# The rank-diagonal mask, with the depool weight made earlier, the W_in work at the front of the prologue, and the mask's product behind the low-rank query and key products

**Trace summary.** One profiled execution on the slowest core, in us unless ns is written; L12 is line 12 of the kernel. 1 busy time (PEld: TensorE's weight loads), 2 busy tenths in 40 slices (PEclk: granted clock), 3 DMA queues, 4 the chain that ended last, 5 costly groups with the idle time before them and its releaser, 6 DMA issues.

```text
span 2349.5 us, 48771 instructions
## 1 busy us (share of the span) xinstructions
PE 2253.4 (96%) x16047; PEld 1668.9 (71%) x16047; DVE 1978.8 (84%) x4399; ACT 1325.6 (56%) x2519; POOL 1213.3 (52%) x940
## 2 busy tenths in 40 slices
PE   4499999999999999999999999999999999999997
PEld 2277777777777777777777777777777777777775
DVE  6788888888888888888888888888888888888885
ACT  2256556655555655655655655565565565565563
POOL 2245555555554555555555555555455555555553
PEclk9799999999999999999999999999999999999999
DMA  4232233233233233233223323323323323322320
GB/s 130 32 41 27 42 45 27 40 45 31 36 44 38 30 43 45 25 42 45 26 41 45 27 40 45 31 36 44 39 29 43 45 25 42 45 26 41 45 13 14
DMA packets 45041, 91.10 MB, mean 39 GB/s; under 512 B 9108, under 2 KB 9204, under 8 KB 45016
## 3 DMA queue, kind: packets, MB, share of 16 engines
q1 hardware_dynamic: 39968, 89.20, 30.3%
q10 hardware_dynamic: 5048, 1.59, 0.3%
HBM read 57.22 MB, written 16.78 MB: 31 GB/s over the span
## 4 chain that ended last, share of the span: by engine, by line
PE 81%; DVE 14%; issue 4%; POOL 0%; ACT 0%; DVEq 0%; SPq 0%; DMA 0%; ACTq 0%; POOLq 0%
PE pair_r L726 9%; PE pair_r L728 8%; PE pair_r L727 8%; PE pair_a L741 6%; DVE o L1210 6%; PE pair_a L881 5%; PE pair_o L940 3%; PE pair_o L874 3%; PE pair_r L764 3%; PE pair_r L720 3%; PE pair_o L749 3%; PE pair_o L756 3%; DVE o L1208 3%; PE pair_o L941 3%; PE pair_o L944 3%
## 5 line engine op out<-in xcount | busy, mean ns | idle before, releaser
L436 POOL TENSOR_TENSOR rs_a<-var_a,minus_half 128x2 f32<-128x2 f32 x64 | 45.1, 705 | 440.5 <-DVE var_a L1118 440.5
L457 POOL TENSOR_TENSOR gate_lo<-gate_l,gate_hi 128x512 fp32r<-128x512 f32 x128 | 160.6, 1276 | 184.7 <-ACT gate_hi L591 184.7
L554 ACT CAST xhat_hi<-pair_o 128x512 fp32r<-128x512 f32 x64 | 37.4, 585 | 234.5 <-PE pair_o L720 234.5
L636 ACT ACTIVATE v_e<-pair_r,onehot_rs 128x512 f32<-128x512 f32 x256 | 155.1, 689 | 24.1 <-PE pair_a L881 24.1
L487 POOL TENSOR_TENSOR state<-state,dec 128x1280 f32<-128x1280 f32 x64 | 149.3, 2333 | 2.6 <-DVE state L1279 2.6
L443 POOL TENSOR_TENSOR state<-state,dec_first 128x1280 f32<-128x1280 f32 x64 | 149.3, 2333 | 1.2 <-DVE dec_first L1301 1.2
L465 POOL TENSOR_TENSOR kt<-k,e1m 128x512 f32<-128x512 f32 x64 | 83.8, 1309 | 128.0 <-ACT e1m L616 128.0
L473 POOL TENSOR_TENSOR o<-o,g_silu 128x512 f32<-128x512 f32 x64 | 81.8, 1278 | 118.7 <-ACT q L628 118.7
L483 POOL TENSOR_TENSOR rs<-var,minus_half 128x1 f32<-128x1 f32 x64 | 35.8, 560 | 193.6 <-DVE var L1297 193.6
L578 ACT ACTIVATE gate_l<-gate_l 128x1024 f32<-128x1024 f32 x64 | 68.0, 1062 | 118.8 <-DVE gate_l L1154 118.8
L475 POOL TENSOR_TENSOR o_rs<-o_var,minus_half 128x8 f32<-128x8 f32 x64 | 128.7, 2010 | 6.9
(11 more groups left out here) (403 smaller groups left out, 7905.0 us busy)
## 6 DMA issues: line engine op xcount, KB each, us to landing
ctx<-in_ctx SPq DMA_DIRECT2D x64, 512.0 KB, 3.6
xs<-in_x SPq DMA_DIRECT2D x64, 256.0 KB, 3.7
depool_last<-depool SPq DMA_DIRECT2D x64, 256.0 KB, 11.1
out<-x_late SPq DMA_DIRECT2D x64, 256.0 KB, 2.0
ctx<-in_L_xattn_W_in SPq DMA_DIRECT2D x1, 1024.0 KB, 6.2
q<-in_L_ffn_Wq SPq DMA_DIRECT2D x2, 256.0 KB, 7.5
state<-in_L_ffn_Wo SPq DMA_DIRECT2D x4, 128.0 KB, 9.2
b_in_s<-in_L_xattn_b_in ACTq DMA_DIRECT2D x1, 256.0 KB
```

The costliest lines, as they stand in the source:

```text
L457: g.tensor_tensor(gate_lo[:, z, :], gate_l[:, z, :], gate_hi[:, z, :].bitcast(F32), ALU.subtract).then_inc(s[lo], 1)
L636: last = sc.mul(v_e[:, e, :], bank[3][:, :], onehot_rs[:, e:e + 1])
```

**Timings so far.**

- time, median of 3 runs: 2347.45 us (2346.93 to 2347.69)
- profiled execution, its own time: 2351.21 us
- span of the profile: 2349.5 us
- PE busy: 2253.4 us, 96% of the span
- PE weight load busy: 1668.9 us, 71%
- DVE busy: 1978.8 us, 84%
- ACT busy: 1325.6 us, 56%
- POOL busy: 1213.3 us, 52%
- PE busy in 400 to 1600 us: 1192.40 us of 1200
- DVE busy in 400 to 1600 us: 1029.82 us of 1200
- POOL busy in 400 to 1600 us: 638.83 us of 1200
- granted PE clock in 400 to 1600 us: 1.00

**Computes.**

```python
x = x + xattn(layernorm(x), ctx, lens, W_in, b_in, g_res, g_init)     # depool recurrence over patches
x = x + ffn(layernorm(x), ...)

# ffn, on x [8, 1024, 512], H = 8 heads of 64, 4 experts:
q1, k1, v = x @ Wq * scale, x @ Wk, x @ Wv
q2 = x @ Wqa @ Wqb * scale
k2 = softmax(x @ Wka @ Wkb, axis=-1)          # per head
gk1 = log_sigmoid(x @ Wg1a @ Wg1b + bg1) / 16
gk2 = log_sigmoid(x @ Wg2a @ Wg2b + bg2) / 16
e = softmax(x @ We); _, idx = top_k(e, 1); mask = one_hot(idx, 4)
# every expert is a gated linear attention over its own tokens alone:
q_e, k_e, gk_e = q2 * (e * mask), k2 * (e * mask), gk2 * mask
o = gla(q1, k1, v, gk1) + sum_over_experts(gla(q_e, k_e, v, gk_e))
# gla: S_t = diag(exp(gk_t)) S_(t-1) + k_t^T v_t ; o_t = q_t S_t
o = o * rsqrt(mean(o * o) + eps) * norm_w * silu(x @ Wga @ Wgb)
return o @ Wo
```

**Change tried.** The mask: instead of turning the one-hot of the experts and multiplying it with itself, DVE scales the identity by each token's rank (`rank_diag`), one bf16 product with a matrix of ones spreads the 128 ranks over all rows, and DVE compares them with its own rank while it applies the mask. This product stands behind the low-rank query and key products and writes to bank 7, the bank of the query product. DVE applies the mask after `gate_l`. The depool weight is made before the sums over the experts, and its exponential earlier on ACT. POOL's two multiplications of the state become one, by the product of both decays. In the prologue W_in is turned, scaled and centred at the front, the means of the weights are made between the counts, and POOL takes the twelve `_lo` splits of Wq, Wk and Wv. Several pairs of semaphores are merged into one (left out below).

```diff
@@ -420,6 +420,10 @@
             pool.wait_ge(s["wo_split"], KC)
             g.memset(state[:, :, :, :], 0.0)
             g.memset(depool_last[:, :], 0.0).then_inc(s["zeroed"], 1)
+            for n, (stage, hi, lo) in enumerate(zip(w_stage, (wq_hi, wk_hi, wv_hi), (wq_lo, wk_lo, wv_lo))):
+                for k in range(KC):
+                    pool.wait_ge(s["weights_rounded"], n * KC + k + 2)
+                    g.tensor_tensor(lo[:, k, :], stage[k][:, :], hi[:, k, :].bitcast(F32), ALU.subtract).then_inc(s["weights_split"], 1)
 
             def step(i, u):
                 a, b, c = i, i - 1, i - 2
...
@@ -436,13 +440,6 @@
                     g.tensor_tensor(rs_a[:, :], var_a[:, :], minus_half[:, 0:2], ALU.pow).then_inc(s["a_rs"], 1)
                 if live(b):
                     g.tensor_copy(x1_late[:, pb, :], x1[:, :]).then_inc(s["x1_moved"], 1)
-                if live(c):
-
-                    at(pool, s["dec_kept"], c)
-                    at(pool, s["state_made"], c - 1)
-                    g.tensor_tensor(state[:, :, :, :], state[:, :, :, :],
-                                    dec_first[:, pc, :, :].unsqueeze(3).to_broadcast([P, PAIRS, SLOTS, DK]),
-                                    ALU.mult).then_inc(s["state_first"], 1)
...
@@ -481,12 +478,13 @@
                     g.tensor_tensor(resid[:, :], depool[:, :], xs[:, pa, :], ALU.add).then_inc(s["resid_made"], 1)
                     at(pool, s["x1_var"], a)
                     g.tensor_tensor(rs2[:, pa:pa + 1], var2[:, :], minus_half[:, 0:1], ALU.pow).then_inc(s["x1_rs"], 1)
-                if live(c):
+                if live(b):
 
                     at(pool, s["state_added"], c)
+                    at(pool, s["dec_kept"], b)
                     g.tensor_tensor(state[:, :, :, :], state[:, :, :, :],
-                                    dec[:, pc, 1, :, :].unsqueeze(3).to_broadcast([P, PAIRS, SLOTS, DK]),
-                                    ALU.mult).then_inc(s["state_made"], 1)
+                                    dec_first[:, pb, :, :].unsqueeze(3).to_broadcast([P, PAIRS, SLOTS, DK]),
+                                    ALU.mult).then_inc(s["state_first"], 1)
 
             run(pool, step)
...
@@ -526,6 +524,15 @@
             sc.copy(w_up_hi[0:LORA, 1, :], w_up_rows[0:LORA, 1, :])
             sc.copy(w_up_hi[64:P, 1, :], w_z_rows[64:P, 0, :])
             sc.copy(w_up_lo[64:P, 1, :], w_z_rows[64:P, 1, :]).then_inc(s["weights_rounded"], 1)
+            act.wait_ge(s["w_in_turned"], 1)
+            for k in range(KC):
+                sc.mul(w_in_t[:, k, :], bank[4 + k][:, :], g_res_s[:, k:k + 1]).then_inc(s["w_in_scaled"], 1)
+            for k in range(KC):
+                act.wait_ge(s["wo_scaled"], k + 1)
+                sc.copy(wo_hi[:, k, :], wo_rows[k]).then_inc(s["wo_rounded"], 1)
+            for k in range(KC):
+                act.wait_ge(s["w_in_made"], 1)
+                sc.copy(w_in_hi[:, k, :], w_in_t[:, k, :]).then_inc(s["w_in_scaled"], 1)
             for n, (stage, hi) in enumerate(zip(w_stage, (wq_hi, wk_hi, wv_hi))):
                 for k in range(KC):
                     act.wait_ge(s["centred"], n * KC + k + 1)
...
@@ -534,10 +541,8 @@
             act.wait_ge(s["centred"], 3 * KC + 1)
             sc.copy(low_hi[:, :, 0:2 * P], w_low)
             sc.copy(low_hi[:, :, 2 * P:2 * P + NE], we_s[:, :, :]).then_inc(s["weights_rounded"], 1)
-            for k in range(KC):
-                act.wait_ge(s["wo_scaled"], k + 1)
-                sc.copy(wo_hi[:, k, :], wo_rows[k]).then_inc(s["wo_rounded"], 1)
-            act.wait_ge(s["g_scaled"], 2)
+            act.wait_ge(s["split_made"], 1)
+            act.wait_ge(s["weights_split"], 3 * KC)
 
             def step(i, u):
                 a, b, c = i, i - 1, i - 2
...
@@ -586,6 +591,11 @@
                     at(act, s["facq_made"], b)
                     at(act, s["qt2_made"], b - 1)
                     sc.mul(q2[:, :], bank[6][:, :], fac_q[:, 0:1]).then_inc(s["q2_copied"], 1)
+                if live(a):
+                    at(act, s["dist_pos"], a)
+                    at(act, s["dep_made"], a - 1)
+                    sc.activation(decay_w[:, :], dist_p[:, :], ACT.Exp, scale=LN_A).then_inc(s["decay_made"], 1)
+                if live(b):
                     at(act, s["l_made"], b)
                     at(act, s["dec_made"], b - 1)
                     sc.copy(gate_hi[:, 0, :], gate_l[:, 0, :]).then_inc(s["l_hi1_made"], 1)
...
@@ -680,20 +684,31 @@
             pe.wait_ge(s["lens_turned"], 2)
             mm(bank[1][:, 0:NCOL], triu[:, :], lens_t, start=True, stop=True)
             mm(bank[2][:, 0:NCOL], ones, lens_t, start=True, stop=True).then_inc(s["sums_made"], 1)
+            pe.wait_ge(s["w_in_in"], 16)
+            for k in range(KC):
+                for m in range(KC):
+                    last = te.transpose(bank[4 + k][:, m * P:(m + 1) * P], w_in_rows[:, m, k * P:(k + 1) * P], ident[:, :])
+            last.then_inc(s["w_in_turned"], 1)
+            for k in range(KC):
+                pe.wait_ge(s["w_in_scaled"], k + 1)
+                last = mm(bank[0][:, :], mean_of, w_in_t[:, k, :], start=(k == 0), stop=(k == KC - 1))
+            last.then_inc(s["means_made"], 1)
+            pe.wait_ge(s["w_in_scaled"], KC)
             for b in range(B):
                 pe.wait_ge(s["count_input_made"], b + 1)
                 for k in range(LC):
                     last = mm(bank[3][:, b * TB:(b + 1) * TB], lo_hot[b % 2][:, k, :], hi_hot[:, b * LC + k, :],
                               start=(k == 0), stop=(k == LC - 1))
                 last.then_inc(s["hot_used"], 1)
+                if b >= 2:
+                    if b == 2:
+                        pe.wait_ge(s["weights_in"], 16 * WEIGHTS)
+                    for n, k in (divmod(2 * (b - 2) + j, KC) for j in range(2)):
+                        last = mm(bank[5 + n][:, :], mean_of if n else mean_of_q, w_stage[n][k][:, :], start=(k == 0), stop=(k == KC - 1))
+                        if k == KC - 1:
+                            last.then_inc(s["means_made"], 1)
             pe.wait_ge(s["count_input_made"], B + 1)
             mm(bank[4][:, 0:NT], ones, bound[:, 0:NT], start=True, stop=True).then_inc(s["sums_made"], 1)
-
-            pe.wait_ge(s["weights_in"], 16 * WEIGHTS)
-            for n, (stage, mean) in enumerate(zip(w_stage, (mean_of_q, mean_of, mean_of))):
...
             pe.wait_ge(s["small_in"], 16 * SMALL)
             pe.wait_ge(s["tables_ready"], 2)
             for k in range(KC):
@@ -701,15 +716,8 @@
             for k in range(KC):
                 last = mm(bank[3][:, 2 * P:2 * P + NE], mean_of, we_s[:, k, :], start=(k == 0), stop=(k == KC - 1))
             last.then_inc(s["means_made"], 1)
-            for k in range(KC):
-                for m in range(KC):
-                    last = te.transpose(bank[4 + k][:, m * P:(m + 1) * P], w_in_rows[:, m, k * P:(k + 1) * P], ident[:, :])
-            last.then_inc(s["w_in_turned"], 1)
-            pe.wait_ge(s["g_scaled"], 1)
-            for k in range(KC):
-                last = mm(bank[0][:, :], mean_of, w_stage[1][k][:, :], start=(k == 0), stop=(k == KC - 1))
-            last.then_inc(s["means_made"], 1)
-            pe.wait_ge(s["g_scaled"], 2)
+            pe.wait_ge(s["split_made"], 1)
+            pe.wait_ge(s["weights_split"], 3 * KC)
 
             def rows(j):
 
...
@@ -814,30 +822,27 @@
                     last.then_inc(s["low_turned"], 1)
                     at(pe, s["x1_made"], b)
                     for k in range(KC):
-                        if k == 2:
-                            at(pe, s["onehot_made"], b)
-                            te.transpose(bank[0][0:NE, 0:P], onehot[:, :], ident[:, :]).then_inc(s["hot_turned"], 1)
                         last = times(bank[7][:, :], xn_hi, xn_lo, wq_hi, wq_lo, k)
                     last.then_inc(s["q1_made"], 1)
 
                     at(pe, s["low_copied"], b)
-                    at(pe, s["hot_t_made"], b)
                     gates().then_inc(s["z_made"], 1)
-                    at(pe, s["a1_masked"], b - 1)
-                    mm(bank[6][:, P:2 * P], onehot_t[:, :], onehot_t[:, :], start=True, stop=True).then_inc(s["same_made"], 1)
                     at(pe, s["dist_made"], b + 1)
                     for k in range(KC):
                         last = keys(k)
                     last.then_inc(s["k1_made"], 1)
-                    at(pe, s["same_used"], b)
+                    at(pe, s["a1_masked"], b - 1)
                     up().then_inc(s["k2_made"], 1)
+                    at(pe, s["rank_made"], b)
+                    at(pe, s["q1_copied"], b)
+                    mm(bank[7][:, 0:P], ones_b[:, :], rank_diag[:, :], start=True, stop=True).then_inc(s["same_made"], 1)
                 if live(c):
                     at(pe, s["a1_masked"], c)
                     at(pe, s["xhat_lo_made"], c + 2)
                     at(pe, s["state_first"], c)
```

(116 more changed lines are left out.)

43 lines of the change are left out of this document (17 added, 26 removed).

**Estimate beforehand.** PE was taken to set the pace in the steady stages, after a prologue with a serial end; 2347.5 us less 18 (prologue) and 17 (loop, trimmed from 20) gives 2312 us, range 2298 to 2330.

**After the run.** The kernel now needs 1.7% less time.

| | before | after |
|---|---|---|
| time, median | 2347.19 us (2346.89 to 2347.69, 4 runs) | 2306.36 us (2303.77 to 2309.04, 4 runs) |
| ratio | | 0.9826, 95% interval 0.9809 to 0.9843 |
| start of the first tile on PE | 88.19 us | 79.27 us |
| mean length of a tile in the loop | 34.82 us | 34.27 us |

The change makes the kernel 41 us faster, 1.7%; forecast were 35 us. The length of a tile is worked out from the starts of DVE's last addition to the output: 201.35 and 2151.13 us before, 56 tiles apart; 190.74 and 2143.84 us after, 57 tiles apart. 0.55 us a tile over 64 tiles are 35 us, and the earlier first tile brings 9 us more. These 44 us fit the two profiled spans (2349.5 and 2303.9 us, 46 us apart) rather than the medians, as the profiled execution of the kernel before took 2351.21 us, 4 us above its median.

What follows compares the result with a forecast made beforehand.

Steps and rivals of the forecast that it cites:

- the prologue: Ahead of the loop: W_in work moves to the front, loop starts at about 70 us instead of 88; minus 18 us, within 10 to 24.
- the loop: Steady tiles: 0.31 us less over 64 tiles, minus 20 us, within 8 to 24; entered in the sum as 17.
- A tile was put at 34.65 us: Steady stages: PE sets the pace, busy 1,192.4 of 1,200 us, for about 34.65 us a tile.
- The wait that goes: Loop: PE's depool product no longer waits for DVE's last addition to o; 0.18 us a tile saved.
- The hole that it goes to: Loop, DVE: the 0.7 us depool weight, ahead of the o sums, falls into the 0.7 us wait for the routed product.
- The mask's products: Loop, PE: two old products go (0.16 and an estimated 0.1 us), the new one costs about 0.12; minus 0.13 us a tile.
- such a way to a slower kernel: Loop: DVE idles for the mask before the softmax shift, PE stalls 0.6 us a tile; 2367 us; chance of slower 0.04.
- POOL's multiplication of the state: Loop, POOL: the 2.33 us multiplication that goes was off the path; no gain counted for it.
- the delay of the tables: Prologue: W_in work at the front, where PE and DVE mostly count boundaries, delays the tables by an estimated 5 us.
- what the loop waits for last: End of the prologue: POOL's twelve splits, starting near 50 us and taking 16 to 20 us, become the last thing waited for.
- the move of the twelve splits to POOL: Prologue: the twelve splits leave DVE for POOL, at 1.3 to 1.7 us each, 16 to 20 us of POOL's time.

**Why the total came out near the forecast though both its terms were off.**

The main cause: the multiplication on DVE that makes the depool weight was moved out of the stretch between the sums over the experts and the addition that PE's depool product waits for. Moved alone in the kernel before (with its exponential on ACT) it brought 24 us (2348.4 to 2324.4 us); moved back alone in the changed kernel it cost 36 us (2306.4 to 2342.4 us), all of the loop's gain. The forecast direction and total were right (35 us forecast, 41 us measured), but the prologue, forecast at 18 us, brought 7, and the loop, forecast at 17 us, brought about 34. That the two errors cancelled is luck. (A tile was put at 34.65 us of PE's work; 1192.4 of 1200 us of a tile of 34.82 us are 34.60 us.)

**The wait that goes.** The forecast took the 0.18 us of idle time that the profile books ahead of the depool product for its price. The mechanism was right, the term was mis-sized: moved alone, the operation brought 0.40 us a tile (34.82 to 34.42 us). The rows of the kernel before show why: the last value product starts at 1195.74 us and is drawn 0.39 us long, while in the stream such products start every 0.23 us; the depool product starts at 1196.31 us, 0.57 us later, and its own two passes take 1.05 us instead of 0.96 us. Idle time counts only from the drawn end. From start to start the wait cost 0.43 us in that tile, close to the 0.40 us measured. The weight load of the depool product, too, started with the product (1196.30 us) instead of 0.22 us ahead of it; what share is due to that was not tested. The Trainium skill, Perfetto Trace Analysis, "Tensor Engine Instruction (MATMUL, LD_WEIGHTS)", says that the profiler estimates a matmul's end from its size instead of observing it; the trace agrees, as the drawn ends of the value products overlap the next starts by 0.16 us (0.39 us long, 0.23 us apart).

**The hole that it goes to.** The forecast put the operation into DVE's 0.7 us wait for the first routed product. This held: in the changed kernel DVE waits there in half of the tiles and for 0.18 us at most, and its last addition ends at 1203.64 us, 0.27 us ahead of the depool product.

**The mask's products.** The forecast put the two old products at 0.26 us a tile (0.16 and an estimated 0.10) and the new one at 0.12 us, and called the difference 0.13 us, where it is 0.14. The old two cost 0.28 us from start to start, and the new one, behind the low-rank products, about 0.17 us, so 0.11 us less. The changed kernel shows about that: with the depool weight moved alone a tile took 34.42 us and in the whole change 34.27 us, 0.15 us less. But the mask alone, in the kernel before, made it 26 us slower (2374.7 us), with a new wait of PE for the softmax shift in front of the second routed product. The forecast had named such a way to a slower kernel (38 us lost because DVE idles for the mask's product ahead of the shift), though not with its reason: DVE did not idle for that product. Two things made the shift later, by 0.86 us against PE's key products. The two mask operations, now behind `gate_l`, stand 0.52 us in front of it. And the 8-element half-mask operation, ahead of which they had stood, began 0.35 us earlier but ended 0.34 us later, because it came to stand beside the whole of POOL's multiplication of the context and took 1.33 us instead of 0.64 us.

**POOL's multiplication of the state.** The forecast called it off the path. This step failed: beside the mask's new place it is on the path. In the changed kernel with both multiplications put back, the time was 2330.1 us, 24 us above the changed kernel's 2306.4 us. The multiplication takes 2.33 us in front of two POOL operations on the inputs (an addition to x, a multiplication of the context) and pushes the second of them beside DVE's half-mask operation. That one takes 1.34 us in the mean with both multiplications and 0.22 us with one. Some 0.6 us of this DVE had to spare, as with one multiplication it waits for ACT in front of `gate_l` (19.9 us in 35 tiles); the rest reaches the softmax shift, and PE waits for it. PE's two routed products then start 1.36 us apart instead of 0.97 us, and 0.39 us over 62 tiles are the 24 us. With one multiplication POOL is done with its inputs before DVE gets there:

```profile
1225.74 1.29 POOL L449 TENSOR_TENSOR ctx<-ctx,g_init_s 128x512 f32<-128x512 f32 x1
...
1228.02 0.21 DVE L1153 SCALAR_TENSOR_TENSOR z_half<-l_rank,l_best,half_z 128x8 fp32r<-128x8 f32 x1
```

POOL's operation ends at 1227.03 us, 1 us ahead of DVE's start. In the kernel before the two met for 0.6 us:

```profile
1186.26 0.64 DVE L1164 TENSOR_TENSOR z_half<-onehot,half_z 128x8 fp32r<-128x8 f32 x1
...
1185.57 1.30 POOL L452 TENSOR_TENSOR ctx<-ctx,g_init_s 128x512 f32<-128x512 f32 x1
```

There DVE had the two mask operations ahead of this one, so it came 0.7 us into POOL's operation and was held for the rest alone. The Trainium skill, SBUF — State Buffer, "Who interferes with whom", states that a DVE instruction with two SBUF inputs contends with a GpSimd instruction that reads SBUF, and calls the ports that the two share an exclusive lock. The traces agree: from 400 to 1600 us DVE's operation ends 0.02 to 0.03 us behind POOL's in every tile of the kernel before, of the one with the mask alone and of the one with both multiplications. Which of the two asked first the traces do not tell: in the last two kernels the profile has DVE's start 0.01 to 0.03 us ahead of POOL's, and yet it was DVE that waited.

**The parts do not add.** Over the changes in their own order: the new prologue alone 7 us less, the depool weight alone 24 us less, which leaves 10 us for the mask and the single multiplication together, the 0.15 us a tile above. Yet these two bring nothing while the depool weight stands late: with it put back a tile took 34.83 us, where the kernel before took 34.82 us. With prologue, depool weight and mask but two multiplications the kernel took 2330.1 us, 18 us less than before: if the first two bring their 31 us there as well, the mask takes 13 us back, and the single multiplication then brings 24 us. The single multiplication without the mask was not run, so what it is worth there is not known.

**The prologue.** Forecast was a start of the loop at 70 us instead of 88 us; measured were 79.27 us, and with the new prologue alone the kernel took 2341.2 us against 2348.4 us, 7 us less instead of 18. Two steps failed. The first is the delay of the tables, forecast at 5 us and measured at 10.6 us (52.26 against 41.63 us). The W_in means now stand ahead of the counts on PE (their row, then the stretch from 20 to 30 us in the form of the stages, with PE's busy time first and the granted clock third from the end):

```profile
24.52 6.53 PE L694 MATMUL pair_z<-ctx,mask 128*128 128x512 f32 x8 [4.68 <-ACT ctx L529]
...
20.00:30.00 10.00, 5.48 (x7) 2.38 (x8) 4.81 (x4) 4.70 (x8) 0.00 (x0) 0.67 1.05 305
```

The four products take 6.5 us, and DVE waited as long for the first counts to be used. The granted clock is 0.67 in the mean of 20 to 30 us, between the levels of 1.2 and 2.4 GHz, after PE had stood idle for 4.7 us; in the kernel before it was 1.00 in this stretch. The clock is not the whole of it: in two other runs with this prologue the profile has 1.00 in the same 10 us, the four products took 5.3 and 5.4 us, and the tables still closed at 51.2 and 51.3 us. The means of Wq, Wk and Wv between the counts added 2.9 us: the counts were done at 46.18 us against 36.81 us. The last 1.3 us came in the short operations behind them.

The second is what the loop waits for last. It was to be POOL, with its splits starting near 50 us; they ran from 57.52 to 75.03 us, and the last was DVE at 79 us, slowed by POOL. W_in's four splits took DVE 6.18 us beside POOL's twelve, and 2.49 us when those were left out, and the first tile then started at 71.56 us, near the forecast 70. The forecast had counted the move of the twelve splits to POOL as work off DVE. It is, but DVE's own splits have two SBUF inputs, too, and wait for POOL's one after the other; the operations behind them were held as well, 7 us in all. What the 7.7 us of that earlier start are worth in time is left open: there is one time only (2301.7 us), 5 us below the changed kernel's median, whose own runs lie 5 us apart.

**What to carry to other kernels.**

Price a wait of a saturated PE from start to start against the same place in an undisturbed stream, not by the booked idle time: here 0.18 us booked were 0.40 us. An operation of POOL is off the path only if moving it brings nothing of POOL's beside a DVE operation that PE will wait for: look for a small DVE operation with two SBUF inputs that is longer than its elements ask for, and for what POOL does at its end. Test a change of several parts both ways, one part alone and one part undone; here one part was worth 24 us by the first and 36 us by the second, and another lost 26 us alone, though the whole won 41.

**What the runs showed of the hardware.**

An 8-element DVE operation with two SBUF inputs took 0.22 us with POOL idle and 1.34 us in the mean beside a POOL multiplication of 128x512 that reads SBUF, and ended 0.02 to 0.03 us behind POOL's end. DVE's softmax shift, which has one of its inputs in PSUM, kept its 0.69 us in every kernel, although it stood beside POOL's gate splits in every tile from 400 to 1600 us. The depool weight's multiplication (128x128, two SBUF inputs) ended 0.14 to 0.16 us behind a POOL operation in every such tile of every kernel, and its length followed from how far into that operation it began: 0.43 us in the mean in the changed kernel and 0.39 us in the one with two state multiplications, 0.91 us in the kernel before with it moved alone, all three beside POOL's gate splits; 0.76 us in the kernel before and 1.28 us in the one with the mask alone, beside POOL's product of k. How long it takes with POOL idle none of these tiles shows.
